# A mixture of experts in a two-layer decoder: the results of both batches scattered to the tokens' rows

**Trace summary.** One profiled execution on the slowest core, in us unless ns is written; L12 is line 12 of the kernel. 1 busy time (PEld: TensorE's weight loads), 2 busy tenths in 40 slices (PEclk: granted clock), 3 DMA queues, 4 the chain that ended last, 5 costly groups with the idle time before them and its releaser, 6 DMA issues.

```text
span 1427.0 us, 19196 instructions
## 1 busy us (share of the span) xinstructions
PE 1112.0 (78%) x6344; PEld 666.2 (47%) x6344; DVE 832.7 (58%) x2198; ACT 573.1 (40%) x1158; POOL 379.7 (27%) x404
## 2 busy tenths in 40 slices
PE   4568877995578973489999889989887798997762
PEld 2224544663335551143333533326554477876651
DVE  3676636666656756766667666708767345223336
ACT  2332136521245741245566436665443334442220
POOL 3411022310253410430000100003324811725561
PEclk9789998995879995599999999999998799998885
DMA  6144647561005030062122312006000213954315
GB/s 189 67 88 89 89 57 251 169 96 13 0 34 124 11 44 0 1 133 35 31 36 36 45 19 28 1 1 189 1 0 35 84 54 103 275 153 120 113 60 206
DMA packets 73887, 109.96 MB, mean 77 GB/s; under 512 B 12865, under 2 KB 53152, under 8 KB 73505
## 3 DMA queue, kind: packets, MB, share of 16 engines
q1 hardware_dynamic: 60032, 72.42, 23.8%
q10 hardware_dynamic: 6848, 19.27, 3.9%
q0 software_dynamic: 6912, 17.06, 3.5%
HBM read 74.75 MB, written 48.89 MB: 87 GB/s over the span
## 4 chain that ended last, share of the span: by engine, by line
PE 53%; DVE 24%; issue 7%; ACT 7%; POOL 6%; DMA 3%; SPq 0%; ACTq 0%; DVEq 0%; POOLq 0%
PE psum L862 5%; PE psum L984 5%; PE psum L832 5%; PE psum L650 5%; PE psum L881 4%; PE psum L1003 3%; PE psum L732 3%; DVE mx L1705 3%; PE psum L743 2%; PE psum L757 2%; PE psum L551 2%; DVE X L1880 2%; POOL rows_by_slot L2032 2%; DVE stats L1320 2%; PE psum L632 1%
## 5 line engine op out<-in xcount | busy, mean ns | idle before, releaser
L1705 DVE TENSOR_REDUCE mx<-psum 128x1 f32<-128x512 f32 (+3 forms) x384 | 200.1, 552 | 86.8 <-PE psum L835 62.3
L832 PE MATMUL psum<-stack_area 96*128 96x512 bf16 (+3 forms) x288 | 99.5, 350 | 46.0 <-DVE mx L1705 44.7
L1974 POOL TENSOR_TENSOR work<-work,small 128x308 f32<-128x308 f32 x128 | 89.8, 706 | 148.5 <-DVE small L1501 148.1
L1225 ACT ACTIVATE work<-psum 128x512 f32<-128x512 f32 (+1 forms) x192 | 94.8, 526 | 78.9 <-PE psum L884 60.4
L1905 POOL TENSOR_SCALAR rstd<-mv 128x4 f32<-128x4 f32 (+1 forms) x26 | 6.2, 238 | 420.8 <-DVE mv L1324 346.5
L732 PE MATMUL psum<-area 128*128 128x308 f32 x256 | 101.0, 481 | 8.8 <-DVE work L1498 5.3
L881 PE MATMUL psum<-stack_area 98*128 98x512 bf16 (+3 forms) x288 | 97.0, 343 | 7.2 <-ACT work L1225 3.6
L1225 ACT ACTIVATE HT<-psum 128x384 f32<-128x384 f32 (+2 forms) x192 | 82.4, 454 | 47.0 <-PE psum L884 31.5
L743 PE MATMUL psum<-const_tile,work 128*77 128x128 f32 x512 | 84.3, 292 | 19.4 <-POOL work L1974 10.4
L984 PE MATMUL psum<-area,work 128*128 x384 | 96.8, 398 | 0.4 <-ACT work L1256 0.4
L1485 DVE TENSOR_REDUCE small<-psum 128x4 f32<-128x308 f32 x128 | 59.0, 461 | 62.7 <-PE psum L735 47.2
(11 more groups left out here) (260 smaller groups left out, 2467.4 us busy)
## 6 DMA issues: line engine op xcount, KB each, us to landing
rows_by_slot<-in_unused_rows ACTq DMA_DIRECT2D x2, 6336.0 KB, 31.4
W<-rows_by_slot SPq DMA_DIRECT2D x48, 264.0 KB, 2.9
outs_by_slot<-work ACTq DMA_DIRECT2D x24, 256.0 KB, 3.8
stack_area<-parts_a0q SPq DMA_DIRECT2D x24, 128.0 KB, 4.2
stack_area<-parts_a0k SPq DMA_DIRECT2D x24, 128.0 KB, 7.0
stack_area<-parts_a1q SPq DMA_DIRECT2D x24, 128.0 KB, 4.7
stack_area<-parts_a1k SPq DMA_DIRECT2D x24, 128.0 KB, 7.6
stack_area<-parts_d0q SPq DMA_DIRECT2D x18, 128.0 KB, 4.2
```

Of the source, the lines that this page charges most:

```text
L832: done = pe.matmul(u.bank(k)[:, 0:cols], stack["q"][0:KSTACK, j, t * P:(t + 1) * P], stack["k"][0:KSTACK, j, half * SPAN:half * SPAN + col ...
L1225: act.activation(p[:, 0:cols], u.bank(k)[:, 0:cols], ACT.Exp).then_inc(*u.empties(k))
L1705: dve.tensor_reduce(mx[:, j, t, half:half + 1], u.bank(k)[:, 0:cols], AX.X, ALU.max).then_inc(*u.empties(k))
L1974: pool.tensor_tensor(ex3, ex3, small[:, of_i + 4:of_i + 8].unsqueeze(2).to_broadcast([P, HPG, CTX]), ALU.mult).then_inc(ctx_prob, 1)
```

**Timings so far.**

| what | value |
|---|---|
| time, median of 3 runs | 1434.59 us (1426.12 to 1438.24) |
| the profiled execution's own time / its span | 1428.32 us / 1427.0 us |
| busy: TensorE, VectorE, ScalarE, GpSimd | 78%, 58%, 40%, 27% of the span |
| granted TensorE clock, 1200 to 1250 us (batch 0's units) | 0.93 to 1.00 |
| granted TensorE clock, 1270 to 1400 us (batch 1's units) | 0.77 to 0.89 |
| TensorE busy, 1225 to 1250 us | 25.00 of 25 us |
| TensorE busy, 1325 to 1350 us | 15.91 of 25 us |
| VectorE busy, 1400 to 1427 us (the tail) | 19.52 of 27 us |

**Reference program.**

```python
def _L1_ffn_ref(hidden_states, gate_w, Wg, Wu, Wd, sg, su, sd):
    H = 256; I = 128; E = 16; K = 4
    ...
    scores = jax.nn.sigmoid(x @ gate_w.T)
    topk_w, topk_ids = jax.lax.top_k(scores, K)
    topk_w = topk_w / topk_w.sum(-1, keepdims=True)
    ...
    eo = jnp.einsum('tei,eih->teh', jax.nn.silu(g) * u, Wd)
    routed = jnp.einsum('teh,te->th', eo, comb)
    shared = jax.nn.silu(x @ sg) * (x @ su) @ sd
    return (shared + routed).reshape(b, s, h)
x = x + _L1_ffn_ref(_layernorm(x, axis=-1), ...)
```

**Patch.** Results of both batches are scattered by token, through eleven buffers instead of three, eight of them in an area that attention has left. The scatters form a stage of their own, `results`: six units of batch 0 are issued before batch 1's dispatch, the others after it. Batch 0's rows come back by plain loads on SyncE's queue from step 12 of batch 1's experts, two steps ahead of their use, in four buffers. Slots lie by partition in DRAM, so that a unit's load reads two neighbouring rows in each partition; `route` computes the new slot numbers on VectorE. The output is stored in pairs of tiles instead of fours.

```diff
-COMBINE_START = 2
+DISPATCH_START, COMBINE_START, COMBINE_LAG = 13, 12, 2
-RETURN_SLOTS = (2, 8)
+RETURN_SLOTS = (4, 8)
-ROW_SLOTS, OUT_SLOTS = 3, 3
-SCATTERED = 1
+ROW_SLOTS, OUT_SLOTS = 3, 11
...
-        unit_out = [work[4 + n] for n in range(OUT_SLOTS)]
+        unit_out = [work[4 + n][:, :] for n in range(3)] + [stack_area[:, n * SPAN:(n + 1) * SPAN] for n in range(OUT_SLOTS - 3)]
...
-            advance(e["experts"](0), other := chain(e["context_out"](1, "e"), e["route"](1)), extra_every=1)
+            other, results = chain(e["context_out"](1, "e"), e["route"](1)), e["results"](0)
+            for n, _ in enumerate(e["experts"](0)):
+                next(other, None)
+                next(other, None)
+                if FIRST_ROUTED[0] + UNIT_STEPS <= n < DISPATCH_START:
+                    next(results, None)
             drain(other)
-            advance(e["experts"](1), other := e["combine"](0), COMBINE_START)
+            results, other = chain(results, e["results"](1)), e["combine"](0)
+            for n, _ in enumerate(e["experts"](1)):
+                next(results, None)
+                if n % 2 == 0:
+                    next(results, None)
+                if n >= COMBINE_START:
+                    next(other, None)
+            drain(results)
             drain(other)
             drain(e["combine"](1))
...
# ScalarE, experts
-                        if b != SCATTERED and use:
-                            act.wait_ge(out_stored[slot].sem, 16 * use)
-                        elif b == SCATTERED and use:
+                        if use:
                             act.wait_ge(out_landed[slot].sem, 16 * UNIT_TILES * use)
-                        elif b == SCATTERED:
-                            act.wait_ge(out_stored[slot].sem, 16 * ROUTED_UNITS // OUT_SLOTS)
-                        act.copy(unit_out[slot][:, :], u_d.bank(d)).then_inc(*u_d.empties(d))
-                        if b != SCATTERED:
-                            act.wait_ge(*u_d.empty(d))
-                            act.dma_start(outs_dram[b][routed * UNIT_TILES * P:(routed + 1) * UNIT_TILES * P, :].rearrange("(s p) d -> p s d", p=P),
-                                          unit_out[slot].rearrange("p (s d) -> p s d", s=UNIT_TILES)).then_inc(*out_stored[slot].up())
+                        act.copy(unit_out[slot], u_d.bank(d)).then_inc(*u_d.empties(d))
...
# VectorE, route (the new slot numbers) and experts (row addresses for both batches)
+                dve.tensor_scalar(m.slot_tile, m.slot_k, 7, None, ALU.arith_shift_right)
+                dve.tensor_scalar(m.slot_k, m.slot_k, P - 1, None, ALU.bitwise_and).then_inc(*steps.up())
+                dve.wait_ge(*steps.now())
+                dve.scalar_tensor_tensor(m.slot_k, m.slot_k, float(ROUTED_UNITS * UNIT_TILES), m.slot_tile, ALU.mult, ALU.add).then_inc(slots_done, 1)
...
-                    if b == SCATTERED and is_routed(b, x):
+                    if is_routed(b, x):
...
# GpSimd, results (was in experts, for batch 1 only); combine's gathers are gone
+            def results(b):
                 m = routing[b]
+                for routed in range(ROUTED_UNITS):
+                    slot, _ = out_slot(b, routed)
+                    pool.wait_ge(*u_down[b].empty(FIRST_ROUTED[b] + routed))
+                    pool.wait_ge(out_rows_done, b * ROUTED_UNITS + routed + 1)
+                    for q in range(UNIT_TILES):
+                        tile = UNIT_TILES * routed + q
+                        pool.indirect_dma_start(outs_dram[b], bass.IndirectOffsetOnAxis(m.out_row[:, tile:tile + 1], 0),
+                                                unit_out[slot][:, q * D:(q + 1) * D], None, bounds_check=SEQ * TOPK - 1,
+                                                oob_is_err=False).then_inc(*out_landed[slot].up())
                     yield
...
# SyncE, experts and combine
-                        sp.dma_start(unit_rows[slot], rows_dram[b][routed * UNIT_TILES * P:(routed + 1) * UNIT_TILES * P, :]
-                                     .rearrange("(s p) n -> p s n", p=P)).then_inc(*unit_landed[slot].up())
+                        sp.dma_start(unit_rows[slot], rows_dram[b].rearrange("(p t) n -> p t n", p=P)[:, routed * UNIT_TILES:(routed + 1) * UNIT_TILES, :]).then_inc(*unit_landed[slot].up())
...
+                slots = RETURN_SLOTS[b]
+                for slot, landing in enumerate(out_landed):
+                    sp.wait_ge(landing.sem, 16 * UNIT_TILES * results_in(slot, b))
                 for t in range(TILES):
-                    sp.dma_start(returned_rows[b][t], by_token[t]).then_inc(*returned_landed[t].up())
-                    yield
+                    if b and t < RETURN_SLOTS[0]:
+                        sp.wait_ge(x_final[0], TILES - RETURN_SLOTS[0] + t + 1)
+                    elif t >= slots:
+                        sp.wait_ge(x_final[b], t - slots + 1)
+                    sp.dma_start(returned_rows[b][t % slots], by_token[t]).then_inc(*returned_landed[t % slots].up())
+                    yield
+                yield from pause(COMBINE_LAG)
...
-                for n in range(SPANS):
+                for pair in range(TILES // 2):
```

More of the change, by code:

```diff
@@ L331, in routing_memory @@
             m.slot_k = take(TILES * TOPK, I32)
+            m.slot_tile = take(TILES * TOPK, I32)
             m.slot_f, m.row_f = take(TILES * TOPK), take(ROUTED_UNITS * UNIT_TILES)
@@ L343, in build @@
         rows_dram = [nc.dram_tensor(f"rows_by_slot{b}", (SLOTS, ROW), F32, kind="Internal").ap() for b in range(BATCH)]
-        outs_dram = [nc.dram_tensor("outs_by_slot", (SLOTS, D), F32, kind="Internal").ap(),
-                     nc.dram_tensor("outs_by_token", (SEQ * TOPK, D), F32, kind="Internal").ap()]
+        outs_dram = [nc.dram_tensor(f"outs_by_token{b}", (SEQ * TOPK, D), F32, kind="Internal").ap() for b in range(BATCH)]
         unit_rows = [W2[:, n * UNIT_TILES * ROW:(n + 1) * UNIT_TILES * ROW].rearrange("p (s n) -> p s n", s=UNIT_TILES) for n in range(ROW_SLOTS)]
@@ L354, in build @@
         of_ht = [HT[0][:, c, :].rearrange("p (k d) -> p k d", k=TOPK) for c in range(DC)]
-        of_rows = [carve(area[1], n * TOPK * D, TOPK * D).rearrange("p (k d) -> p k d", k=TOPK) for n in range(2)]
-        returned_rows = [of_h[0], of_h[0] + of_h[1] + of_ht + of_rows]
+        of_rows = [[carve(area[b], n * TOPK * D, TOPK * D).rearrange("p (k d) -> p k d", k=TOPK) for n in range(2)] for b in range(BATCH)]
+        of_w = [carve(W1, n * TOPK * D, TOPK * D).rearrange("p (k d) -> p k d", k=TOPK) for n in range(2)]
+        returned_rows = [of_h[0] + of_rows[0], of_h[1] + of_rows[1] + of_ht + of_w]
         class Spline:
@@ L421, in build @@
         unit_landed = [Landing(sem(f"unit{n}_landed")) for n in range(ROW_SLOTS)]
-        out_stored = [Landing(sem(f"out{n}_stored")) for n in range(OUT_SLOTS)]
         out_landed = [Landing(sem(f"out{n}_landed")) for n in range(OUT_SLOTS)]
-        gathered = [Landing(sem(f"gathered{n}")) for n in range(RETURN_SLOTS[0])]
         returned_landed = [Landing(sem(f"returned{n}_landed")) for n in range(RETURN_SLOTS[1])]
@@ L486, in is_routed, with out_slot, results_in @@
             return 0 <= n - FIRST_ROUTED[b] < ROUTED_UNITS
+        def out_slot(b, routed):
+            n = b * ROUTED_UNITS + routed
+            return n % OUT_SLOTS, n // OUT_SLOTS
+        def results_in(slot, b):
+            return len(range(slot, (b + 1) * ROUTED_UNITS, OUT_SLOTS))
         u_rows = [turns((0, 1), ROUTED_UNITS) for _ in range(BATCH)]
@@ L1006, in experts @@
                     yield
+            def results(b):
+                yield from pause(ROUTED_UNITS)
             def combine(b):
-                yield from pause(TILES if b == SCATTERED else TILES * TOPK)
+                yield from pause(TILES + COMBINE_LAG)
             in_order(dict(linear_inputs=linear_inputs, linear_heads=linear_heads, attention_out=attention_out, feature_inputs=feature_inputs,
                           context=context, context_out=context_out, spline=spline_layer, attention_inputs=attention_inputs, maxima=maxima,
-                          weighted=weighted, masked_inputs=masked_inputs, route=route, experts=experts, combine=combine,
+                          weighted=weighted, masked_inputs=masked_inputs, route=route, experts=experts, results=results, combine=combine,
                           between=lambda where: None))
@@ L1264, in experts, with results @@
                         routed = d - FIRST_ROUTED[b]
-                        slot, use = routed % OUT_SLOTS, routed // OUT_SLOTS
+                        slot, use = out_slot(b, routed)
                         act.wait_ge(*u_d.full(d))
-                        if b != SCATTERED and use:
-                            act.wait_ge(out_stored[slot].sem, 16 * use)
-                        elif b == SCATTERED and use:
+                        if use:
                             act.wait_ge(out_landed[slot].sem, 16 * UNIT_TILES * use)
```

(55 more changed lines are left out.)

**Forecast.** TensorE was taken to pace the sorted experts, slowed by combining batch 0 through GpSimd's gathers and VectorE's idling on them. Terms: -40 - 8 + 10 + 2 = -36 us, giving 1399 us, range 1384 to 1421.

**Outcome.** New time over old: 0.9693, so faster.

The changed kernel takes 1391.79 us (median of 10 runs, 1385.13 to 1394.94), the kernel before 1435.51 us (median of 10, 1426.12 to 1438.24): ratio 0.9693, 95% interval 0.9665 to 0.9722. The spans of the two profiled executions are 1384.5 and 1427.0 us, 42.5 us apart. Busy shares of the span hardly moved: TensorE 79%, VectorE 61%, ScalarE 41%, GpSimd 28%.

The account below looks back on a forecast made before the run.

Parts of the forecast that it names:

- combining batch 0 inside batch 1's loop: Batch 1's sorted experts: combining batch 0 there was said to cost 45 us, 136 us taken for 91 us of work.
- Two scatters and a gather for each unit: GpSimd in batch 1's loop: 3.9 us issued per unit; without gathers two scatters cost 2.6 us, below TensorE's 3.25.
- 40 us won in the loop: Batch 1's 28 units: 40 us gained by taking the 32 gathers from GpSimd and loading tokens back plainly.
- 45 us less 5: Batch 1's loop: 45 us lost before, of which combining on VectorE still costs some 5 us over TensorE's pace.
- 10 us lost because the eighteenth result of batch 0 waits for the seventh's scatter: Batch 0's end: with eleven buffers, the result computed at 1246.6 waits for a scatter landing near 1257, about 10 us.
- about 3 were forecast for the six units ahead of it: Batch 1's dispatch on GpSimd: six units of batch 0's scatters go ahead and delay it by about 3 us.
- GpSimd's queue ends near 1362 us, just as TensorE ends: GpSimd from 1252 us: 84 scatters take 110 us, to about 1362, just as TensorE ends.
- The strongest rival: GpSimd: scatters at 2.0 us instead of 1.3 make it the limit, about 1450 us; slower by over 1% had 0.04.
- A tail of 22 us: After the last product: loading and combining batch 1 stays a tail of 22 us.
- The bubble between the batches: It and batch 0's last combining were to leave the end, together another 8 us gained.
- 5 us of combining over TensorE's pace: VectorE in batch 1's loop: combining, 2 us in each of eight steps, costs some 5 us over TensorE's pace.
- 2 us for the new slot numbers and addresses: Extra index steps and address arithmetic: 2 us added to the sum.

**Why the prediction was right.**

Faster by 36 us was forecast, 1399 us in a range of 1384 to 1421; measured were 1391.79 us, 43.7 us less than before. The mechanism, combining batch 0 inside batch 1's loop, was right; within it the prediction did not tell the wait from the queue.

- **The main cause of the gain** is that VectorE, which every unit of the experts passes through, no longer waits in order for a gather that has only just been issued. Before, VectorE stood 42.1 us in all on such gathers; the units behind it dried up, TensorE idled 32.2 us on VectorE, and batch 1's 28 units took 135.9 us. After the change these waits are gone and the units take 94.4 us. When the kernel before was given three steps between a tile's last gather and its combining (and two more return buffers for them), with every gather still on GpSimd, the units took 105.4 us and the kernel 1411.78: this lag alone brings 30.5 of the 41.5 us. The same kind of wait put elsewhere costs 28.8 us: when the changed kernel was made to fetch batch 0's rows from step 2 instead of step 12, SyncE, which loads the units' rows, waited in order for scatters not yet landed, TensorE idled 26.8 us without rows, and the kernel took 1420.62 us, though GpSimd had no gathers.
- **Two scatters and a gather for each unit, 3.9 us of GpSimd's queue, against two at 2.6 us:** the prediction named this beside the wait, as if both set the old pace. The queue lengthened the wait, but its rate was the second limit, not the first: twelve issues of 1.3 us are 15.6 us, four units took about 20.6, and GpSimd stood idle for most of the difference. It came to the front once the lag was there: GpSimd then issued without a pause, ScalarE waited 34.7 us for result buffers, VectorE still stood 15.9 us on late gathers, and the units stopped at 105.4 us instead of 94.4. What the whole change gains over the lag lies in the units, 94.4 against 105.4 us, and in the tail, 18.5 against 32.7 us, less the wait of 10 us in batch 0. The lag kernel has three result buffers and the changed one eleven, but that does not explain the units: the changed kernel with three took 92.2 us for them. So the rest belongs to the third indirect DMA of each unit and to VectorE's remaining waits for it; no run separates these two.
- **40 us won in the loop:** 41.5. The prediction priced the loss, 45 us less 5, as one sum. The trace divides it: 27.7 us are TensorE's idle time, and 13.9 us its own busy time. After a gap of 4.79 us the granted clock was 0.50 (1.2 GHz) for 5 us, and the same instructions took nearly twice as long; over the six gaps 13.9 us are about 2.3 us each, an estimate. This part was in the 45 us, unseen. The Trainium skill (TensorE: Matmul & The Clock Gate, section "HAM oscillation — how this bites in real kernels") tells of a matmul loop in which the wait for a transfer makes every round begin at the slow level. By that account removing the waits also gives back busy time, and the trace agrees: 103.7 us of the same work became 89.8.
- **10 us lost because the eighteenth result of batch 0 waits for the seventh's scatter, which stands behind batch 1's dispatch:** the copy waited 9.97 us. Counted from the end of batch 0's dispatch, that of batch 1 ended 3.7 us later than before, where about 3 were forecast for the six units ahead of it: 1.8 us because it took longer with the sixth unit's scatters in it, and 1.9 because its slot numbers came later. With three buffers the wait was 36.13 us and the time 1417.68 us, while batch 1's units stayed at 92.2: the eleven buffers carry batch 0 past the dispatch and do nothing for batch 1's pace.
- **GpSimd's queue ends near 1362 us, just as TensorE ends:** the last scatter ended at 1361.6 us, the last down product at 1366.0. The strongest rival, 2.0 us for a scatter in a long queue, did not come: the interval stayed at 1.28 us in the row of scatters behind the dispatch. (Its price was added up wrongly as well: an end at 1420 us and a tail of 22 make 1442, not about 1450.)
- **A tail of 22 us:** mis-sized. It was 18.5 us. The prediction took the loading of batch 1's rows as part of the tail; it now runs beside the shared units, its first load 3.1 us before the last product ends. The tail shrank by 8.9 us, of which 4.7 are batch 0's combining gone from the end (5.3 us from the last product to the loads before, 0.6 to the combining now) and about 3.4 the hidden load. The 0.8 us that remain lie behind the first combining, where the output is now stored in pairs of tiles; no run takes that apart.
- **The bubble between the batches,** counted among the 8 us gained at the end, hardly shrank: from the last gate product of batch 0 to the first of batch 1 it was 7.3 us before and is 6.6 us after. With the tail's 8.9 us that makes 9.6 us where 8 were forecast. The profiled executions differ by 42.5 us, 6.5 more than the forecast sum: 1.6 here, 1.5 in the units, 1.7 because the new address work, put at 2 us, adds only 0.3 beyond the wait of 10 us that contains it, and 1.7 ahead of the experts (batch 0's dispatch made its last issue at 1140.18 us before and at 1138.48 us after). The last is no gain but the difference of two executions.
- **5 us of combining over TensorE's pace:** near in size, by another path. The units took 94.4 us against 91, so 3.4. But TensorE waited only 0.3 us on VectorE there, and 4.2 us for the units' rows, which SyncE loads in order behind loads of results that wait for a tile to be combined. That the size came out near is luck.
- **2 us for the new slot numbers and addresses:** the right size, but counted beside the wait of 10 us that contains it. Batch 1's dispatch began 1.9 us later than before, counted from the last issue of batch 0's; without the three index instructions it began 1.4 us later. This moves the scatter that the eighteenth result waits for, and so is part of the 9.97 us. Outside the wait 0.3 us are left of the 7.9 us by which batch 1 begins later (-1.7 + 10.0 - 0.7 + 0.3). With the old slot order the kernel took 1392.32 us. The shorter row loads bring nothing either: they turn 33.2% of the DMA engines' time into 32.3%, with a third fewer packets. The Trainium skill (DMA: Bandwidth & Descriptors, section "Specifications") puts the smallest transfer for full rate at 512 bytes. By that figure rows of 1,056 bytes (a load of 264 KB for 256 rows) were long enough as they lay, and the run with the old order agrees.

**What to carry to other kernels.**

Where an engine's stream holds both the units' work and a side job that consumes transfers, put some steps between the issue of a transfer and the instruction that waits for it: here a wait in order stopped everything behind it on VectorE, and then TensorE. Ask at which step the data is sure to be there, and start the side job then; the same loads placed ten steps earlier cost 28.8 us here. Buffers should be counted by how long the consumer's queue is blocked by other work, and the kernel whose queue issues more can be the faster one: here 96 indirect DMAs of results took the place of 80 scatters and gathers.

**What the runs showed of the hardware that was not expected.**

In the changed kernel indirect DMAs of 128 rows went out every 1.26 to 1.30 us, 0.96 to 0.99 busy and 0.30 between, for the dispatch (1,056 bytes a row) as for the results (1,024), from 1211.94 to 1322.77 us without a pause, with DMA shares between 0.40 and 0.85. A single gap of 26.8 us left TensorE at half clock when it came back, in the changed kernel that combines from step 2: the granted clock was 0.50 from 1307.44 to 1312.50 us and 1.00 from 1315 us, and four transposes took 1.12 us, against 0.60 in the steady loop of the same kernel.
